# Cross-attention and quantised feed-forward on one core: keys split 64 + 13, two heads to a transpose, eight heads to an attention product

### What is the reference?

```python
def attn(xn, ctx):                      # per batch; 16 heads of 32, 77 keys
    q = (xn @ Wq.T + bq); k = (ctx @ Wk.T + bk); v = (ctx @ Wv.T + bv)
    p = softmax(q_h @ k_h.T * 32**-0.5)           # [2048, 77] for each head
    return concat_h(p @ v_h) @ Wo.T + bo

def fq(x, clip):  s = sigmoid(clip) * max(abs(x)) / 127; return clip_(round(x / s), -128, 127) * s
x = x + attn(layernorm(x), ctx)
xq = fq(layernorm(x), clip_x)                     # one scale for the whole tensor
h = fq(silu(xq @ wfq(w_gate).T) * (xq @ wfq(w_up).T), clip_down)
x = x + h @ wfq(w_down).T                         # wfq: fake quantisation by row
```

### Which lines change?

The 77 keys of a head are split into 64 and 13. GpSimd's normalisation of eight heads becomes three operations: the first 64 keys are packed side by side, and the last 13 keys go, in two operations, into a zero-filled tile of 16 columns for each head. A transpose then takes 128 columns: two heads' first 64 keys, or the tails of eight heads. Ten transposes of a tile of 512 rows take the place of sixteen. The products with v take 64 rows by 32 columns for a head, and one product of 64 rows by 128 columns adds the tails of four heads; eight heads end at once in two banks. v is laid out for this by ten DMAs after it is computed, in a buffer that is zeroed at the start. Each copy of a transpose out of PSUM is now of one bank, seven by ScalarE and three by VectorE. The order of both parts of a tile changes too, with the places of the LayerNorm steps in it. Some small tiles move to other memory (bo into wdT, dev partly elsewhere); the columns of Wv, bv and Wo are permuted on input.

```diff
-SECOND_HALF = [("Q", 0), ("T", 0), ("Q", 1), ("A", 0), ("T", 1), ("Q", 2), ("A", 1), ("T", 2), ("Q", 3), ("A", 2),
-               ("T", 3), ("A", 3)]
-TAKEN = [("Q", 0), ("T", 0), ("Q", 1), ("T", 1), ("A", 0), ("Q", 2), ("T", 2), ("A", 1), ("Q", 3), ("A", 2),
-         ("T", 3), ("A", 3)]
-LN2_AT = {("T", 0): "M", ("A", 0): "01", ("A", 1): "23", ("A", 2): "R"}
+SPLIT = 64
+TAIL = 16
+SPARED = TAIL - (KEYS - SPLIT)
+OCTETS = HEADS // (2 * GH)
+CHUNKS = GH + 1
+SECOND_HALF = [("Q", 0), ("T", 0), ("T", 1), ("T", 2), ("T", 3), ("Q", 1), ("T", 4), ("Q", 2), ("A", 0),
+               ("Q", 3), ("T", 5), ("T", 6), ("T", 7), ("T", 8), ("T", 9), ("O", 0), ("A", 1)]
+COPY1 = (1, 3, 6)
+LN2_AT = {("T", 3): "M", ("T", 4): "01", ("Q", 2): "23", ("A", 0): "R"}
...
@@ SyncE, once, in the first tile
+            def move_v():
+                sp.wait_ge(sem("v_bias"), B)
+                sp.wait_ge(sem("tail0"), 2)
+                for a in range(2):
+                    sp.dma_start(v_home(slice(a * SPLIT, (a + 1) * SPLIT), a), v_groups(v_whole[0:SPLIT])[:, :, :, a, :])\
+                      .then_inc(sem("v_moved"), 16)
+                for j in range(P // TAIL):
...
@@ GpSimd
+            pool.memset(v_sb[:, :, :], 0.0).then_inc(sem("tail0"), 1)
+            pool.memset(tails[:, :, :, :], 0.0).then_inc(sem("tail0"), 1)
...
+            def octet(t, k, o):
+                width = 2 * GH * KEYS
+                heads = inv[:, k, 2 * GH * o:2 * GH * (o + 1)]
+                raw = pr[:, k, o * width:(o + 1) * width].rearrange("p (h n) -> p h n", n=KEYS)
+                for a in range(2):
+                    ins = pool.tensor_tensor(
+                        tails[:, k, o, a * SPLIT:(a + 1) * SPLIT].rearrange("p (c n) -> p c n", n=TAIL)[:, :, SPARED:],
+                        raw[:, a::2, SPLIT:], heads[:, a::2].unsqueeze(2).to_broadcast([P, GH, KEYS - SPLIT]), ALU.mult)
+                done(ins, "tails")
+                after(pool, "tails", t, nth_half(t, k, o))
+                rows = pr[:, k, o * width:o * width + 2 * GH * SPLIT].rearrange("p (h n) -> p h n", n=SPLIT)
+                done(pool.tensor_tensor(rows, raw[:, :, 0:SPLIT], heads.unsqueeze(2).to_broadcast([P, 2 * GH, SPLIT]),
+                                        ALU.mult), "probs")
...
@@ ScalarE, first part
-                    if not last and k == SUBS - 1 and not first:
+                    if not last and k in (0, SUBS - 1) and not first:
                         x_lead(t + 1, k)
                     if not first:
                         exps(t, k, 0)
...
@@ VectorE, second part
-                    if s == ("A", 0) and nth2 is not None:
+                    if s == ("T", 8) and nth2 is not None:
                         ln1(t + 2, par, nth2)
...
@@ TensorE
-            def p_T(t, g):
...
+            def p_T(t, n):
+                o, c = n // CHUNKS, n % CHUNKS
+                if c == 0:
+                    after(pe, "probs", t, nth_half(t, SUBS - 1, o))
+                if n >= 4:
+                    after(pe, *copy_of(n - 4)[:1], t, copy_of(n - 4)[1])
...
+                for k in range(SUBS):
+                    if c < GH:
+                        first = o * 2 * GH * KEYS + c * P
+                        src = pr[:, k, first:first + P]
+                    else:
+                        src = tails[:, k, o, :]
+                    m = pe.transpose(t_bank(n)[:, k * P:(k + 1) * P], src, ident[:, :])
+                done(m, "pT")
+            def attn(t, par, o):
+                for n in range(o * CHUNKS, (o + 1) * CHUNKS):
+                    after(pe, *copy_of(n)[:1], t, copy_of(n)[1])
...
+                for a in range(2):
+                    rows = slice(a * SPLIT, (a + 1) * SPLIT)
+                    pe.matmul(ps[:, 6 + a, :], v_home(rows, 1 - a)[:, par, o, :], pT[rows, GH, :], start=True, stop=False)
+                for c in range(GH):
+                    for a in range(2):
+                        rows = slice(a * SPLIT, (a + 1) * SPLIT)
+                        m = pe.matmul(ps[HD * c:HD * (c + 1), 6 + a, :],
+                                      v_home(rows, a)[:, par, o, c * HD:(c + 1) * HD], pT[rows, c, :],
+                                      start=False, stop=True)
...
                     scores(t, par, k, 0)
-                    if not last and k == SUBS - 1:
+                    if not last and k in (0, SUBS - 1):
                         x_T(t + 1, 1 - par, k)
+                    if k == 0:
+                        scores(t, par, k, 1)
                     if not (last and k in LAST_FILL.values()):
                         o_proj(t - 1, k)
-                    if not last and k < SUBS - 1:
+                    if not last and 0 < k < SUBS - 1:
                         x_T(t + 1, 1 - par, k)
-                    scores(t, par, k, 1)
+                    if k:
+                        scores(t, par, k, 1)
```

More of the change, by code:

```diff
@@ L52 @@
 PIECES = [(0, 1), (1, 3), (3, 6), (6, 9), (9, IT)]
-SECOND_HALF = [("Q", 0), ("T", 0), ("Q", 1), ("A", 0), ("T", 1), ("Q", 2), ("A", 1), ("T", 2), ("Q", 3), ("A", 2),
-               ("T", 3), ("A", 3)]
-TAKEN = [("Q", 0), ("T", 0), ("Q", 1), ("T", 1), ("A", 0), ("Q", 2), ("T", 2), ("A", 1), ("Q", 3), ("A", 2),
-         ("T", 3), ("A", 3)]
-LN2_AT = {("T", 0): "M", ("A", 0): "01", ("A", 1): "23", ("A", 2): "R"}
+SPLIT = 64
[7 more added lines that the diff above has]
+LN2_AT = {("T", 3): "M", ("T", 4): "01", ("Q", 2): "23", ("A", 0): "R"}
 LAST_FILL = {("Q", 0): 2, ("Q", 1): 3}
-LN2_AT_LAST = {("T", 1): "M", ("T", 2): "01", ("T", 3): "23R"}
+LN2_AT_LAST = {("T", 4): "M", ("A", 0): "01", ("T", 7): "23R"}
 BEGUN = 2
@@ L76 @@
     xT=KT, x_lead=KT, x_trail=KT, q_proj=KT, q_lead=KT, q_trail=KT,
-    scores=2 * SUBS, neg_max=2 * SUBS, exps=2 * SUBS, row_sum=SUBS, inv_sum=2 * SUBS, probs=2 * SUBS,
-    pT=2 * KT, pT_copy0=KT, pT_copy1=KT, attn=2 * KT, o_lead=KT, o_trail=KT, res_bias=1,
+    scores=2 * SUBS, neg_max=2 * SUBS, exps=2 * SUBS, row_sum=SUBS, inv_sum=2 * SUBS, tails=2 * SUBS, probs=2 * SUBS,
+    pT=OCTETS * CHUNKS, pT_copy0=OCTETS * CHUNKS - len(COPY1), pT_copy1=len(COPY1), attn=KT, o_lead=KT, o_trail=KT, res_bias=1,
     o_proj=SUBS, x1=SUBS, ln2_stats=SUBS, ln2_mean=SUBS, ln2_keep=1, ln2_var=1, ln2_rstd=1, neg_mean=1,
@@ L152, in build @@
         kbd = sb(s1, "kbd", [P, B, 2, KT, HK], F32R)
-        v_sb = sb(s1, "v_sb", [KEYS, B, C], F32)
+        v_sb = sb(s1, "v_sb", [P, B, C], F32)
         stage = sb(s1, "stage", [P, 2, I], F32)
         pr = sb(s1, "pr", [P, SUBS, HEADS * KEYS], F32)
-        pT = sb(s1, "pT", [KEYS, GH, TILE], F32)
-        bo_b = sb(s1, "bo_b", [P, C], F32)
-        dev = sb(s1, "dev", [P, 2, C], F32)
+        tails = sb(s1, "tails", [P, SUBS, OCTETS, P], F32)
+        pT = sb(s1, "pT", [P, CHUNKS, TILE], F32)
+        dev = sb(s1, "dev", [P, C], F32)
         neg_mean = sb(s1, "neg_mean", [P, SUBS], F32)
@@ L175, in build @@
         top.enter_context(s0)
-        sb(s0, "under_raw", [P, 4, 2, SUBS, C], F32)
+        sb(s0, "under_dev", [P, 2, 2, SUBS, C], F32)
+        dev_last = sb(s0, "dev_last", [P, 2, SUBS, C], F32)
+        sb(s0, "under_raw", [P, 2, SUBS, C], F32)
         kv_raw = sb(s0, "kv_raw", [P, 2, KT, C], F32)
@@ L200, in col, with dev_of @@
             return cst[:, c:c + 1]
-        ctx_sb = dev[:, :, :].rearrange("p s c -> p (s c)")[:, 0:KT * B * KEYS].rearrange("p (k n) -> p k n", k=KT)
+        ctx_sb = wdT[:, 2:5, :].rearrange("p k c -> p (k c)").bitcast(F32)[:, 0:KT * B * KEYS]\
+            .rearrange("p (k n) -> p k n", k=KT)
+        def dev_of(t, k):
+            if not isinstance(t, int) or t < TILES - 2:
+                return dev[:, :]
+            return dev_last[:, t % 2, k, :]
         ctx_k = pr[:, 0, 0:KT * B * KEYS].rearrange("p (k n) -> p k n", k=KT)
@@ L206, in build, with v_groups, v_home @@
         wq_raw, wo_raw = res[:, 0, :, :], res[:, 1, :, :]
+        bo_b = wdT[:, 0:2, :].rearrange("p k c -> p (k c)").bitcast(F32)
+        bv_b, v_whole = pT[0:KEYS, 0, :], pT[0:KEYS, 1:1 + B, :]
+        V_MOVES = 2 + P // TAIL
+        def v_groups(ap):
+            return ap.rearrange("p b (o a d) -> p b o a d", o=OCTETS, a=2)
+        def v_home(rows, a):
+            return v_groups(v_sb[rows, :, :])[:, :, :, a, :]
         PAIRS = I // P
@@ L263, in x_bank, with t_bank, copy_of @@
             return ps[:, 2 if k == KT - 1 else 0, :]
+        def t_bank(n):
+            return ps[:, 2 + n % 4, :]
+        def copy_of(n):
+            mine = [m for m in range(OCTETS * CHUNKS) if (m in COPY1) == (n in COPY1)]
+            return ("pT_copy1" if n in COPY1 else "pT_copy0"), mine.index(n)
         def s_bank(t, k, hf):
@@ L294, in _ @@
             sp.dma_start(wv_raw, WvT.rearrange("(k p) n -> p k n", p=P)).then_inc(sem("ld_wv"), 16)
-            sp.dma_start(pT[:, 0, :], bv.partition_broadcast(KEYS)).then_inc(sem("ld_bv"), 16)
+            sp.dma_start(bv_b, bv.partition_broadcast(KEYS)).then_inc(sem("ld_bv"), 16)
```

(121 more changed lines are left out.)

### What does the profiler show before the change?

The page is one execution under the profiler, slowest core; times in us unless marked ns, Lnnn a source line. Parts: engine busy times, 40 slices in busy tenths (PEclk is TensorE's granted clock), DMA queues, the critical chain, the costliest instruction groups (busy, mean ns, idle before and its releaser), DMA issues.

```text
span 687.5 us, 11138 instructions
## 1 busy us (share of the span) xinstructions
PE 618.0 (90%) x3668; PEld 390.9 (57%) x3668; DVE 535.6 (78%) x1031; ACT 412.2 (60%) x1098; POOL 231.5 (34%) x166
## 2 busy tenths in 40 slices
PE   2686999999999999999998786999999999699996
PEld 2553778677687686776875654344444444244442
DVE  3855568979779789797886777688888987876986
ACT  1555268676696686765867565465555554499700
POOL 3742485475653954757434510000000000001100
PEclk9887899999999999999999796899999999989999
DMA  8701223153413531314118331211111013349667
GB/s 290 273 0 62 92 47 115 46 118 123 114 41 123 153 122 58 94 61 130 47 62 226 86 104 70 76 55 62 62 62 61 0 75 126 138 179 298 126 109 175
DMA packets 34610, 73.23 MB, mean 107 GB/s; under 512 B 19579, under 2 KB 20091, under 8 KB 29320
## 3 DMA queue, kind: packets, MB, share of 16 engines
q1 hardware_dynamic: 33384, 65.10, 29.3%
q0 software_dynamic: 1184, 7.61, 5.9%
HBM read 45.83 MB, written 22.55 MB: 99 GB/s over the span
## 4 chain that ended last, share of the span: by engine, by line
PE 70%; DVE 11%; DMA 7%; issue 6%; ACT 4%; SPq 1%; DVEq 0%; ACTq 0%
PE ps L1454 17%; PE ps L1210 13%; PE ps L1308 12%; PE ps L1285 8%; PE ps L1267 5%; PE ps L1491 5%; PE ps L1299 4%; DMA out<-x1in 2%; DMA wdT<-stage 2%; DMA res<-WqT 2%; PE ps L1227 2%; DVE hst L1114 1%; PE ps L1481 1%; ACT pr L571 1%; DVE hmax L1117 1%
## 5 line engine op out<-in xcount | busy, mean ns | idle before, releaser
L1454 PE MATMUL ps<-xqT,wguT 128*128 128x512 bf16 x704 | 157.4, 384 | 0.8 <-DVE xqT L1088 0.6
L571 ACT ACTIVATE pr<-ps,nmx 128x77 f32<-128x77 f32 x512 | 134.0, 362 | 39.6 <-DVE nmx L842 38.0
L1454 PEld LDWEIGHTS ps<-xqT,wguT 128*128 128x128 bf16 x704 | 68.2, 99 | 86.8 <-issue 4.5
L1308 PE MATMUL ps<-wo,oT 128*128 128x512 f32 x384 | 103.5, 418 | 6.7 <-DVE oT L871 6.7
L475 POOL TENSOR_TENSOR pr<-pr,inv 128x616 f32<-128x616 f32 x64 | 78.0, 1219 | 90.5 <-DVE inv L858 90.5
L707 ACT ACTIVATE sg<-ps,sgu_x 128x512 f32<-128x512 f32 x88 | 60.5, 687 | 78.2 <-PE ps L1454 75.7
L1210 PE MATMUL ps<-xT,wq 128*128 128x512 f32 x384 | 100.7, 414 | 4.9 <-DVE xT L827 4.9
L512 POOL DMA_DIRECT2D out<-x1in x7 | 6.6, 938 | 247.9 <-DVE x1in L1160 247.9
L1308 PEld LDWEIGHTS ps<-wo,oT 128*128 128x128 f32 x384 | 72.2, 196 | 24.6 <-DVE oT L871 8.9
L1210 PEld LDWEIGHTS ps<-xT,wq 128*128 128x128 f32 x384 | 73.0, 197 | 20.9 <-DVE xT L827 4.9
L1491 PE MATMUL ps<-wdT,wguT 128*128 128x512 bf16 x308 | 69.4, 389 | 3.8 <-DVE wguT L1153 3.8
(11 more groups left out here) (123 smaller groups left out, 855.8 us busy)
## 6 DMA issues: line engine op xcount, KB each, us to landing
res<-x SPq DMA_DIRECT2D x8, 1024.0 KB, 5.3
out<-res SPq DMA_DIRECT2D x8, 1024.0 KB, 4.5
x1in<-out SPq DMA_DIRECT2D x8, 1024.0 KB, 4.9
xin<-x SPq DMA_DIRECT2D x7, 1024.0 KB, 6.5
out<-x1in POOLq DMA_DIRECT2D x7, 1024.0 KB, 8.2
stage<-w_gu SPq DMA_DIRECT2D x11, 512.0 KB, 3.8
h_dram<-hst SPq DMA_DIRECT2D x22, 256.0 KB, 2.0
hs<-h_dram SPq DMA_DIRECT2D x2, 2816.0 KB, 11.5
```

The source lines that it names most:

```text
L571: m = act.activation(pr[:, k, h * KEYS:(h + 1) * KEYS], src, ACT.Exp, bias=nmx[:, k, at:at + 1], scale=-1.0, **sums)
L1308: m = pe.matmul(o_bank(t, k), oT[:, a, g, k * P:(k + 1) * P], wo[:, b, g, :], start=(g == 0 and s == 0), stop=(g == KT - 1 and s == 2))
L1454: m = pe.matmul(ps[:, 2 * GU_BANK[n] + part, :], wguT[:, k, part * I + it * P:part * I + (it + 1) * P], xqT[:, par, k, :], start=(k == 0), ...
```

### What were the times without the change?

| | before |
|---|---|
| device time, median of 3 (us) | 685.39 (683.82 to 688.55) |
| profiled execution: its time / span (us) | 689.22 / 687.5 |
| mean granted TensorE clock | 0.951 |
| TensorE busy | 618.0 us, 90% |
| VectorE busy | 535.6 us, 78% |
| ScalarE busy | 412.2 us, 60% |
| GpSimd busy | 231.5 us, 34% |
| chain that ended last | TensorE 70%, VectorE 11%, DMA 7%, issue 6%, ScalarE 4% |

### Did it help?

The edit cost 7.1% of the run time.

The changed kernel takes 734.89 us (median of 4, 731.71 to 736.49) beside 684.88 us of the kernel before: ratio 1.0714, 95% interval [1.0684, 1.0743]. It is slower, as forecast, but by 50 us where 15 were forecast, and outside the range.

A forecast was written before the change was run, and what follows sets the result against it. TensorE, almost always busy, would gain, but the LayerNorm 1 chain through VectorE and GpSimd close behind would stall it: +20 for five tiles, -4, -4, -2, +4, about +14, so 700 us, range 686 to 713.

The forecast's parts named there:

- TensorE's own sum: Attention pass: transposes 2.8 us less a tile, products about the same 4.2, gaps 1 to 1.5 less; about 4 us gained.
- The step to the stall: Second part of a tile: LayerNorm 1 statistics about 4 us later on VectorE, GpSimd ending near 237, TensorE stalling some 8 us.
- +4 us a tile: Tiles 2 to 6: x transposes about 2.6 us later with 1.4 us more work behind them, +4 us in each.
- Tile 1 is spared: Tile 1: no stall counted, because tile 0 has no LayerNorm 2 work.
- -10 us for the second parts of tiles 0, 6 and 7, +4 for the start: Outside the five tiles: -2 for tile 0, -4 each for tiles 6 and 7, +4 for zero fills and moves of v.
- the 4 us forecast for it: Tile 7: 4 us less.
- forecast 2: Up to tile 1: +4 for zero fills and moves of v, -2 for tile 0.
- forecast 20: Five tiles, 2 to 6, at +4 us each: +20 us.
- forecast -8: From tile 6 on: -4 for the second part of tile 6 and -4 for tile 7.
- the 4 of the forecast: Each tile: TensorE alone would gain about 4 us from shorter transposes and closed gaps.
- the 1 to 1.5 us from closed gaps: Each tile: gaps on TensorE ahead of the products and at the tile's end give another 1 to 1.5 us.
- The 663 us that I gave for a kernel without the stall: Rival: statistics early enough, stall 1 or 2 us, 4 us gained in seven tiles; faster by over 1% had 0.14.

### Why was the prediction right about the way and wrong about the size?

**The main cause.** The change moves VectorE's LayerNorm 1 statistics of tile t+2 near the end of the second part of tile t, behind more of VectorE's steps, while TensorE now wants the transposes of that tile's x (the x transposes below) earlier. GpSimd needs 1.0 + 8.24 us between the two, so TensorE sits idle for 7.5 to 8.5 us in each of six tiles, and then works at 1.2 instead of 2.4 GHz for a while. With the statistics alone moved forward again, and all else of the change left in, the kernel took 684.42 us instead of 734.89: all the loss. With the kernel before left as it was and its statistics alone moved back it took 751.34 us (one run) instead of 685.56. A tile takes 54.1 us where it took 45.6, and a little over half of these 8.5 us is the half clock behind the stall. The late statistics are sufficient, and within the changed kernel they are what the loss hangs on.

**TensorE's own sum: right for the work.** I had said 2.8 us a tile less in transposes, from 7.5 to 4.7. From their start to the start of what follows, sixteen transposes take 1.73 us in both kernels and the four of the tails 0.35, so it is 4.2 us a tile where the old sixty-four took 6.9: 2.8 less. (My 7.5 and 4.7 came from the 1.88 us of the chain, which goes by the ends of steps.) The products of an octet take 1.06 us for the tails and 1.02 us for the eight heads, 4.2 us a tile, as forecast: sixteen records (instructions in the trace, two for a product) of 64 rows by 32 columns take 1.02 us and eight records of 77 rows by 32, four heads, took 1.00, so the two halves of the rows do work at once. The Trainium skill (TensorEngine Tiling (Array Packing), Key Properties) says that separate tiles of the array can load and multiply in parallel; the trace agrees with these two durations.

**The step to the stall: right.** I had put the statistics about 4 us later within the second part, a stall of some 8 us, and the statistics' lateness as its cause. They came 5.5 us later, and the stall was 8.4. Of the 5.5 us, 2.2 are VectorE's idle time before three of its maxima (1.13 + 0.19 + 0.85), as ScalarE and VectorE take turns at the one buffer that the change leaves; I had counted those maxima by their durations alone.

**The term that failed: "+4 us a tile".** I had summed it from x transposes 2.6 us later than before and 1.4 us more of projection behind them. It was 8.5 (54.1 against 45.6). What I left out was the clock: I took all work behind the stall at full clock, and the granted clock there was 0.50. With 30 useless products in the stall, which leave the wait for GpSimd as it is, the kernel took 709.14 us and the period fell to 49.6: 4.5 of the 8.5 us are work at half clock behind the stall (six projection products took 2.93 us there, and 1.65 with the stall filled). The other 4.0 are about what I had summed. The new order of the first part is a share of the 8.5: with it alone put back the kernel took 719.69 us, 2.5 us less in each of six tiles, part of it at half clock.

**"Tile 1 is spared": wrong.** TensorE stalls in it for 7.54 us. I argued that tile 0 has no LayerNorm 2 work, so that VectorE would be early. But in its fixed order the statistics stand behind a copy of a transpose that TensorE makes late in the second part, and no lack of other work brings them ahead of it.

**"-10 us for the second parts of tiles 0, 6 and 7, +4 for the start": both wrong.** The start costs nothing: the first x transposes in the loop of tile 0 start at 60.14 us, and at 60.56 before. From the first x transposes of tile 6 to the end the changed kernel is 3.2 us slower (364.9 against 361.7), not some 8 faster: the rest of tile 6, which begins at half clock behind its stall, takes 46.3 us against 41.0, and the second part of tile 7 gives back 1.6 of the 4 us forecast for it (32.3 against 33.8 us from its first transposes of probabilities to the end of the attention pass). The first part of tile 7 takes 0.2 us more, and what follows the attention pass 0.7 us less. TensorE's waits for ScalarE's exponentials in tile 7 are no part of the loss: they are 2.32 and 3.47 us, and were 2.10 and 3.62, and the mean granted clock of that first part is 0.78 in both kernels. The account closes: 1.5 us up to tile 1 (forecast 2), 42.6 for the five periods (forecast 20), 3.2 behind (forecast -8), 47.3 in all, which is the difference of the spans.

**Where TensorE's gain went.** With the stall gone the change only breaks even, although TensorE has less to do. The single buffer for the deviations holds it back: with a second buffer in free memory as well, the kernel took 669.98 us (0.9774 of the kernel before, interval 0.9736 to 0.9812), 14.4 us less. That is 2.4 us a tile below the kernel before (43.1 against 45.6), not the 4 of the forecast: the 2.8 us of transposes came, but the 1 to 1.5 us from closed gaps did not. Between 100 and 340 us TensorE is idle 13.9 us, 2.5 a tile, where it was 11.2, 2.1 a tile, before. So the split of the keys and the new order together are worth having (the new order of the second part was not tried apart from the split), and two side effects of the change, a step put late and a buffer halved, hid it. The 663 us that I gave for a kernel without the stall was 7 us too low even for the version with both put right.

### What carries over to other kernels?

When a change frees the bounding engine, look for the chain that ran just behind it and count its slack before and after: here 1.4 us of slack became 8.4 us of stall, and moving one line undid it. Price a stall of TensorE with the clock behind it, from rows at the lower clock of the same trace, and not by its length alone; and where two engines pass a buffer back and forth, count their turns and not their durations. In a fixed order of instructions a step is no earlier than the latest wait ahead of it, however little work stands there.

### What did the runs show of the hardware that was not expected?

Idle time of 8.4 us in a tile cost 4.5 us more in work at half clock, and thirty extra products of 7.08 us in each of six tiles made the kernel 26 us faster. Where TensorE was busy except for gaps of at most 2.0 us (statistics moved forward, one buffer), the mean granted clock was 0.96 over 240 us, and 1.00 with two buffers, where its longest gap was 1.0 us. Two groups of products on different halves of the rows ran at once: eight heads of 64 rows by 32 columns took 1.02 us where four heads of 77 rows took 1.00.
